# Sinkhorn products of the younger chains made on GpSimd instead of VectorE

## What was changed

In a slot with three living chains, GpSimd makes the products of the two younger ones, and VectorE that of the oldest. With two living chains GpSimd makes all products of the younger and every second of the older. With one chain nothing moves. The sums stay on VectorE. GpSimd's own work is spread between the rounds: three fetches, three spreads and a mask in a slot of stage A, and in stage C the four `spread_u2` and `attn_rows` of the next group, which stood together before.

```diff
+def on_pool(slot, c, m):
+    alive = [n for n in range(NCHAIN) if 0 <= slot - 4 * n - 4 < 12]
+    if len(alive) == 1 or not (4 <= m <= 52 or 55 <= m < 103):
+        return False
+    if c == alive[0]:
+        return len(alive) == 2 and m % 2 == 1
+    return True
...
 # VectorE, tick_first (m == 52 and 55 <= m < 103 likewise)
-                    k_weigh(c, m - 3, (m - 4) % 2 == 1)
+                    if not on_pool(slot, c, m):
+                        k_weigh(c, m - 3, (m - 4) % 2 == 1)
...
 # GpSimd
+            def k_weigh(c, n, row):
+                if n == 1:
+                    pool.wait_ge(k_a[c], 4)
+                pool.wait_ge(k_uv[c], n)
+                pool.tensor_tensor(st[c].rearrange("p (t i j) -> p t i j", i=4, j=4),
+                                   (kr if row else kc)[c]
+                                   .rearrange("p (t i j) -> p t i j", i=4, j=4),
+                                   bc(uv[c].rearrange("p (t j) -> p t j", j=4), 2,
+                                      [P, CP, 4, 4]), ALU.mult).then_inc(k_w[c], 1)
+
+            def ticks(slot, k, pts):
+                for turn in rounds(slot, k, pts):
+                    for c, m in turn:
+                        if on_pool(slot, c, m):
+                            if m < 52:
+                                k_weigh(c, m - 3, (m - 4) % 2 == 1)
+                            elif m == 52:
+                                k_weigh(c, HALF - 1, False)
+                            else:
+                                k_weigh(c, m - 4, (m - 55) % 2 == 1)
...
                 else:
+                    ticks(b, 0, A_PTS)
                     spread_c(b)
+                    ticks(b, 1, A_PTS)
                     spread_l(b)
+                    ticks(b, 2, A_PTS)
                     if b + 1 < NGRP:
                         spread_m(b + 1)
+                    for n in range(3, 6):
+                        ticks(b, n, A_PTS)
                     mask(b)
+                ticks(b, 6, A_PTS)
                 if b + 3 < NGRP:
                     pool.wait_ge(bdm_ok[1 - u], (b + 1) // 2 + 1)
                     fetch(m_g, tab_m, b + 3, 0, m_in)
+                ticks(b, 7, A_PTS)
                 if b + 2 < NGRP:
                     pool.wait_ge(bdc_ok[u], body + 1)
                     fetch(c_g, tab_c, b + 2, 1, c_in)
+                ticks(b, 8, A_PTS)
+                if b + 2 < NGRP:
                     pool.wait_ge(bdl_ok[u], body + 1)
                     fetch(lg_g, tab_lg, b + 2, 2, l_in)
+                for n in range(9, A_PTS):
+                    ticks(b, n, A_PTS)
...
+            pool.wait_ge(d_ok[0], 2)
+            for j in range(2):
+                spread_u2(0, j)
             attn_rows(0)
+            for j in range(2, 4):
+                spread_u2(0, j)
             for g in range(NGRP):
-                if g % 4 == 0:
-                    pool.wait_ge(d_ok[g // 4], 2)
-                for j in range(4):
-                    spread_u2(g, j)
-                if g + 1 < NGRP:
-                    attn_rows(g + 1)
+                for n in range(C_PTS):
+                    if g + 1 < NGRP:
+                        if n == 0 and (g + 1) % 4 == 0:
+                            pool.wait_ge(d_ok[(g + 1) // 4], 2)
+                        if n in (0, 1, 4, 5):
+                            spread_u2(g + 1, (0, 1, 4, 5).index(n))
+                        if n == 6:
+                            attn_rows(g + 1)
+                    ticks(NGRP + g, n, C_PTS)
```

More of the change, by code:

```diff
@@ L1014, in k_add, with tick_first @@
                 dve.tensor_reduce(s4(c), t4(c), AX, ALU.add).then_inc(k_sum[c], 1)
-            def tick_first(c, m):
+            def tick_first(slot, c, m):
                 p0 = c * CP
@@ L1050, in tick_first @@
                         dve.wait_ge(k_a[c], 4)
-                    k_weigh(c, m - 3, (m - 4) % 2 == 1)
+                    if not on_pool(slot, c, m):
+                        k_weigh(c, m - 3, (m - 4) % 2 == 1)
                 elif m == 52:
-                    k_weigh(c, HALF - 1, False)
+                    if not on_pool(slot, c, m):
+                        k_weigh(c, HALF - 1, False)
                 elif m == 53:
@@ L1064, in tick_first @@
                 elif 55 <= m < 103:
-                    k_weigh(c, m - 4, (m - 55) % 2 == 1)
+                    if not on_pool(slot, c, m):
+                        k_weigh(c, m - 4, (m - 55) % 2 == 1)
                 elif m == 103:
@@ L1129, in ticks @@
                     for c, m in turn:
-                        tick_first(c, m)
+                        tick_first(slot, c, m)
                     for c, m in turn:
```

## The program it belongs to

```python
def sinkhorn_log(logits, num_iters=50, tau=0.1):
    Z = logits / tau
    def step(carry, _):
        u, v = carry
        u = -logsumexp(Z + v[..., None, :], axis=-1)
        v = -logsumexp(Z + u[..., :, None], axis=-2)
        return ((u, v), None)
    (u, v), _ = scan(step, (u0, v0), None, length=num_iters)
    return exp(Z + u[..., :, None] + v[..., None, :])

x = x + attn(cond(x, A1, B1, ids1))          # stage A
h = cond2(x, A2, B2, ids2)
H_res = (1 - g) * I + g * sinkhorn_log(H_res_logits(h))
x = x + (einsum("btij,btjc->btic", H_res, streams(h)) + branch(h, H_pre, H_post))   # stage C
```

## The kernel as it stood

| | before |
|---|---|
| time, median of 3 runs | 789.29 us (784.68 to 790.93) |
| profiled execution: own time, span | 796.63 us, 794.8 us |
| granted TensorE clock, mean | 0.748 of full speed |
| TensorE busy | 538.2 us (68%) |
| VectorE busy | 519.8 us (65%), 1,218 instructions |
| ScalarE busy | 315.8 us (40%) |
| GpSimd busy | 205.2 us (26%), 212 instructions |
| VectorE busy, 230 to 430 us | 36.0, 38.3, 38.1, 40.7 of each 50 us |
| VectorE busy, 480 to 680 us | 46.5, 45.6, 45.0, 45.7 of each 50 us |
| chain of work that ended last | issue 33%, VectorE 28%, TensorE 17%, GpSimd 9% |

### One profiled run, no edit

The page is one execution under the profiler, slowest core; times in us unless marked ns, Lnnn a source line. Parts: engine busy times, 40 slices in busy tenths (PEclk is TensorE's granted clock), DMA queues, the critical chain, the costliest instruction groups (busy, mean ns, idle before and its releaser), DMA issues.

```text
span 794.8 us, 15030 instructions
## 1 busy us (share of the span) xinstructions
PE 538.2 (68%) x5260; PEld 372.3 (47%) x5260; DVE 519.8 (65%) x1218; ACT 315.8 (40%) x1120; POOL 205.2 (26%) x212
## 2 busy tenths in 40 slices
PE   2397558777766557627334286866977789889995
PEld 1375347555545346515232153433544455456553
DVE  3200313566667767777868759999999999975332
ACT  0023314445544555465455524444344444331110
POOL 0110624223323302311201242211422333335430
PEclk9789567866666776677575576657797789979998
DMA  9961398856550633552445012554677679888997
GB/s 365 328 215 56 83 311 251 282 175 206 179 185 21 208 100 136 197 170 57 149 125 220 7 47 92 200 201 179 243 250 277 210 278 348 307 323 296 409 399 278
DMA packets 92047, 166.19 MB, mean 209 GB/s; under 512 B 12406, under 2 KB 62339, under 8 KB 90883
## 3 DMA queue, kind: packets, MB, share of 16 engines
q1 hardware_dynamic: 86850, 146.70, 53.2%
q0 software_dynamic: 3840, 9.77, 4.1%
q10 hardware_dynamic: 1280, 8.75, 2.7%
HBM read 124.62 MB, written 44.76 MB: 213 GB/s over the span
## 4 chain that ended last, share of the span: by engine, by line
issue 33%; DVE 28%; PE 17%; POOL 9%; SPq 5%; ACT 4%; DMA 3%; DVEq 0%; POOLq 0%; ACTq 0%
DVE zone L1007 12%; DVE zone L1014 8%; PE ps L581 6%; DVE xt L1166 5%; PE ps L589 3%; SPq L251 3%; DMA cbuf<-tab_t 2%; PE ps L384 2%; POOL c_g L1180 2%; POOL lg_g L1180 2%; POOL m_g L1180 2%; POOL mbd L1189 2%; ACT zone L712 1%; PE ps L559 1%; PE ps L444 1%
## 5 line engine op out<-in xcount | busy, mean ns | idle before, releaser
L1007 DVE TENSOR_TENSOR zone<-zone 128x256 f32<-128x256 f32 x388 | 192.0, 523 | 65.9 <-ACT zone L716 64.8
L712 ACT ACTIVATE zone<-zone 128x64 f32<-128x64 f32 x396 | 100.0, 256 | 248.5 <-DVE zone L1014 239.0
L581 PE MATMUL ps<-cbuf 128*64 128x256 f32 x1024 | 154.2, 448 | 57.1 <-DVE xt L1166 22.9
L1014 DVE TENSOR_REDUCE zone<-zone 128x64 f32<-128x256 f32 x388 | 148.2, 412 | 4.0
L581 PEld LDWEIGHTS ps<-cbuf 128*64 128x64 f32 x1024 | 79.0, 159 | 117.8 <-issue 64.5
L1166 DVE TENSOR_TENSOR xt<-xt,ps 128x512 f32<-128x512 f32 x128 | 85.3, 679 | 53.7 <-PE ps L589 41.1
L1279 POOL TENSOR_TENSOR ubuf<-d_all,u_all 128x512 f32<-128x512 f32 x64 | 68.2, 1089 | 127.6 <-PE ps L559 106.3
L444 PE MATMUL ps<-xt,bt 128*32 128x128 f32 x2048 | 81.2, 332 | 24.3 <-issue 24.3
L1220 POOL TENSOR_TENSOR prob<-prob,con 128x512 f32<-128x512 f32 x16 | 20.8, 1299 | 291.2 <-ACT prob L696 291.2
L444 PEld LDWEIGHTS ps<-xt,bt 128*32 128x32 f32 x2048 | 74.2, 153 | 31.9 <-issue 28.9
L589 PE MATMUL ps<-av,obd 32*128 32x256 f32 x512 | 83.7, 450 | 0.0
(11 more groups left out here) (126 smaller groups left out, 587.5 us busy)
## 6 DMA issues: line engine op xcount, KB each, us to landing
xt<-in_x SPq DMA_DIRECT2D x32, 1024.0 KB, 6.7
xt<-in_xrow SPq DMA_DIRECT2D x32, 1024.0 KB, 7.9
out<-xt SPq DMA_DIRECT2D x32, 1024.0 KB, 5.2
bt<-in_bx SPq DMA_DIRECT2D x256, 64.0 KB, 2.0
cbuf<-tab_t SPq DMA_DIRECT2D x128, 128.0 KB, 3.3
zone<-in_b2g ACTq DMA_DIRECT2D x2, 2048.0 KB, 10.1
cbuf<-in_a2c ACTq DMA_DIRECT2D x4, 1024.0 KB, 20.6
tab_t<-av SPq DMA_DIRECT2D x8, 512.0 KB
```

Source lines behind the costliest of these rows:

```text
L581: pe.matmul(ps[64 * q:64 * q + 64, 4 + j, h * HD:(h + 1) * HD], ut[:, u, j, n * P + 64 * q:n * P + 64 * q + 64], t2[:, u, 2 * j + q, :], s ...
L712: act.activation((lrow if row else lcol)[c], small[c], ACT.Ln).then_inc(k_ln[c], 1)
L1007: dve.tensor_tensor(t4(c), (kr if row else kc)[c] .rearrange("p (t i j) -> p t i j", i=4, j=4), bc(uv[c].rearrange("p (t j) -> p t j", j=4 ...
L1014: dve.tensor_reduce(s4(c), t4(c), AX, ALU.add).then_inc(k_sum[c], 1)
```

## Expected

The prediction took the loop of a round, not any engine's total, to bound slots with two or three chains. +48 us, +16 us and -32 us summed to +32 us, giving 820 us, range 772 to 860.

## On the chip

New time over old: 1.0427, so slower.

The changed kernel takes 824.53 us (median of 4 runs, 818.62 to 827.75), the kernel before 789.62 us beside it: a ratio of 1.0427, 95% interval 1.0372 to 1.0482, slower by some 35 us (the difference of the medians). The profiled execution took 823.3 us, with a span of 821.5 us and a mean granted clock of 0.754.

What follows compares the result with a forecast made beforehand.

Steps and rivals of the forecast that it cites:

- The products of a round go one after the other, so that each of 176 rounds loses 0.27 us: +48 us.: Sixteen slots with two or three living chains: products in sequence, 1.71 us in a three-chain round, lengthen the rounds, +48 us.
- The two engines do not multiply side by side.: Products on VectorE and GpSimd: they do not overlap, so a three-chain round's products take 0.36 + 2 x 0.674 = 1.71 us.
- GpSimd's fetches and spreads stand in the loop: +16 us: Slots with two or three chains: GpSimd's own work now sits in the round's loop, perhaps 1 us a slot, +16 us.
- VectorE's other work no longer holds up the young chains: -32 us.: Between rounds: VectorE's additions, masks and copies stop delaying younger chains' products, about 2 us a slot, -32 us.
- The last slots, with one chain or none, stay as they are.: Last slots, with one living chain or none: the change costs or gains nothing there.
- If the products hide wholly, 760 us.: GpSimd's products hide behind VectorE's sums and additions; a third of 88 us comes off: 760 us. Faster by over 1%: 0.25.

## Review

### Why the forecast of 820 us came true, and its reasons did not

The main cause of the 35 us is the place of `attn_rows` in GpSimd's program: with the attention rows and the gather of the next group issued ahead of that group's spreads, and everything else of the change kept, the kernel took 788.07 us, 1.0004 of the kernel before. In the changed kernel the gather comes late, and TensorE waited 54.8 us for it in eight groups. By itself, with all products back on VectorE, the new order costs 16 us (804.07 us against 787.64); the moved products that stand ahead of the gather in GpSimd's program make it 35. With the gather early, the products cost nothing in sum that shows.

That the forecast of 820 us lay 4.5 us from the measured 824.53 is luck. Its sum was +48 us for longer rounds, +16 for GpSimd's own work in the loop and -32 for VectorE's work out of it, together +32; these three came to nothing together where the gather went early, and a wait that the sum does not hold cost about as much.

- **"The products of a round go one after the other, so that each of 176 rounds loses 0.27 us: +48 us."** This step failed. A round of three chains in stage A repeated after 2.43 us, where the sum had about 2.75 and the kernel before 2.54. The products took 1.51 us, not 1.71: they go nearly one after the other, but GpSimd's first starts 0.14 us behind VectorE's and is done 0.91 us after VectorE's began (0.36 + 0.674 = 1.03 in the sum), and its second takes 0.60. The rest of the round took 0.92 us (2.43 less 1.51), where the sum had 0.91 and then added 0.13 for handovers between engines. That is one round; for all of stage A, with the products on GpSimd there and stage C left as before, the kernel took 788.48 us, 0.9985 of before. The count of 176 rounds also treats them alike: by the kernel's schedule the 16 slots have 187, of which 43 have three products and 60 only one.
- **"The two engines do not multiply side by side."** This held for the most part. VectorE's product took 0.85 us when a spread of 1.05 us on GpSimd had begun 0.49 us earlier. GpSimd's product, 0.64 us where it meets no work of VectorE, took 0.77 us when it began 0.14 us behind VectorE's product of 0.42, and that one was not stretched. The sums went on beside GpSimd's products at 0.418 us each (0.412 before). The hold was 0.1 to 0.3 us in such pairs, and the round was not longer for it. The Trainium skill, "SBUF — State Buffer", section "Who interferes with whom", says that a VectorE operation with both inputs in SBUF contends with GpSimd's reads, that issue order decides who blocks, and that `tensor_reduce` never contends. These pairs agree: 0.85 us for the VectorE product that came second, 0.77 us for the GpSimd product that did. Why VectorE's product of 2.97 us in the kernel before ended behind GpSimd's spreads, though by its record it began 0.61 us ahead of them, no run here shows.
- **"GpSimd's fetches and spreads stand in the loop: +16 us"; "VectorE's other work no longer holds up the young chains: -32 us."** Neither was measured as a term of its own. With products moved in stage A alone, both together with the rounds come to 0.9985. In stage C the spreads do wait behind products: with all products moved and the gather early, TensorE waited 33.8 us for them in slots 16 to 23, and those slots were no longer for it (202.0 us against 201.4). Its waits for VectorE's additions fell from 22.0 to 5.0 us there, those for ScalarE's copies from 19.2 to 9.4, and its granted clock was 0.81 instead of 0.75; which of these paid for the 33.8 us is not shown.
- **"The last slots, with one chain or none, stay as they are."** This failed most plainly: they grew from 120.4 to 133.1 us. No product moves there; GpSimd's order does. With that order alone and all products on VectorE they took 134.7 us. The traces' landing times show the wait: in these slots of the changed kernel the first matmuls of each group begin 0.1 us after its gather lands, up to 10.4 us after its issue, while the adapters that they also read had landed before.
- **What was not seen.** The diff shows it: before, GpSimd ran spreads of g, rows of g + 1, spreads of g + 1; after, spreads of g + 1, rows of g + 1. The spreads of g + 1 wait for buffers that TensorE frees as it transposes that group, so the rows and the gather come later by most of a group. The gather for group 2 was issued 44.8 us ahead of that group's first addition in VectorE before, 22.1 us ahead with the new order but no product moved (issued at 500.47, addition at 522.6), 26.9 with the products moved and the gather early (488.16, 515.1), and 9.1 after the whole change, where the four spreads also stand behind the products of six points. That is how order and products together lose 16.6 us in slots 16 to 23 when neither loses anything there without the other.
- **"If the products hide wholly, 760 us."** Did not come either. With the products moved and the gather early, VectorE was relieved of 92 us (519.8 to 427.8) and the time stayed: the round is a loop through VectorE, GpSimd and ScalarE, and the round of three chains read above was shorter by 0.11 us, no more. VectorE's sums waited 59.3 us for GpSimd's products in slots 16 to 23 instead. The Trainium skill, "Perfetto Trace Analysis", section "Optimizing Scalar/DVE Operations", warns that offloading between these two engines might not help, for their shared port; the time agrees (1.0004), though the rows name the wait of the loop rather than the port.

What stays open: the rows and the gather were moved together, and neither by itself, though the landing times name the gather. What the moved products cost or give at an unchanged clock is not shown either; the ten runs with the gather early had a mean granted clock of 0.767 to 0.781, the 19 of the kernel before 0.753 to 0.780.

### What to carry to other kernels

When an in-order engine gets new work between its old pieces, write down its program order before and after and look for the piece that moved behind something that waits: here a prefetch that slipped by most of a group cost more than the work that was moved. A busy engine in a loop of several engines need not be the limit: price the loop's period, one latency after another, before expecting much from relieving one of its stations. A total that comes out as forecast proves no term of the sum; look for the stretch in which the theory says that nothing changes.

### What the runs showed of the hardware

A gather issued by GpSimd took 4.0 to 10.4 us from issue to landing (median 4.5) in the changed kernel, 3.9 to 9.5 (median 5.1) before, though the instruction itself takes 0.98 us; the matmuls that read it waited for the longest ones as well. Products of 128x256 float32 with both inputs in SBUF on VectorE and GpSimd, in the changed kernel: GpSimd's alone took 0.63 to 0.66 us; begun at the same time as VectorE's it took 0.91, begun 0.14 us behind it 0.77, 0.19 us behind it 0.73, and 0.29 us behind it 0.64 again, with VectorE's at 0.41 to 0.43 each time. A VectorE product that came 0.49 us into a GpSimd operation of 1.05 us took 0.85 us.
